# Chunk 0 of an attention and feed-forward kernel: second half of queries, values and scores in three rounded passes, loads by tiles, reordered exponentials

## The diff under test

Of chunk 0, queries of the second half (tokens 256 to 511), values of tiles 2 and 3 and scores of tiles 2 and 3 are computed in three rounded passes; ScalarE and VectorE make the high and low parts of the normed chunk for it, beside the float32 copy, and of those queries. The chunk is loaded in four DMAs of one tile each. On ScalarE the exponentials of tile 2 stand ahead of the third weight sum. The last tile's transposed probabilities go to two banks and are copied in two halves. TensorE turns the probabilities of tile 1 ahead of the values of tile 2.

```diff
--- before.py
+++ after.py
@@ -233,6 +233,7 @@
         lo_set = [sem(f"hid{n}_lo_set") for n in range(3)]
         ff_psum, ff_read = sem("ff_psum"), sem("ff_read")
         xT0_set, qT0_set = sem("xT0_set"), sem("qT0_set")
+        xT0_hi_set, xT0_lo_set, qT0_lo_set = sem("xT0_hi_set"), sem("xT0_lo_set"), sem("qT0_lo_set")
         v0_psum, v0_set = sem("v0_psum"), [sem(f"v0_set{i}") for i in range(3)]
         pT0_set = [sem(f"pT0_set{j}") for j in range(TT)]
         fT0_psum, fT0_hi_set, fT0_lo_set = sem("fT0_psum"), sem("fT0_hi_set"), sem("fT0_lo_set")
@@ -250,10 +251,10 @@
             eng.wait_ge(low_flag_set, stage + 1)
             eng.reg_load(flag, low_flag[0:1, stage:stage + 1].bitcast(i32))
 
-        def load_x0(eng, h):
-            eng.dma_start(x_tok[:, h * 2 * D:(h + 1) * 2 * D].rearrange("p (j d) -> p j d", j=2),
-                          x_in[0, h * H:(h + 1) * H, :].rearrange("(j p) d -> p j d", p=P)
-                          ).then_inc(x0_loaded[h], 16)
+        def load_x0(eng, j):
+
+            eng.dma_start(x_tok[:, j * D:(j + 1) * D], x_in[0, j * P:(j + 1) * P, :]
+                          ).then_inc(x0_loaded[j // 2], 16)
 
         def wait_piece(eng, n):
             eng.wait_ge(piece_loaded[n], 16)
@@ -316,6 +317,7 @@
 
             sources = dict(W_PARTS)
             load_x0(sp, 0)
+            load_x0(sp, 2)
             sp.dma_start(dense_raw[:, DT * D:2 * DT * D], ov_in).then_inc(dense_loaded, 16)
             for n in range(len(pieces)):
                 if n == FLAG_PIECES[1][0]:
@@ -558,23 +560,28 @@
                                ).then_inc(sum_eps_set, 1)
 
             def first():
+
                 copy(half_of(xT0, 0), two(main[0]), xT_psum, 1, xT0_set)
+                copy(half_of(xT_hi, 0), two(main[0]), xT_psum, 1, xT0_hi_set)
                 copy(half_of(qT0, 0), two(side[0]), q_psum, 1, qT0_set, scale=SCORE_SCALE)
                 copy(half_of(xT0, 1), two(main[1]), xT_psum, 2, xT0_set)
+                copy(half_of(xT_hi, 1), two(main[1]), xT_psum, 2, xT0_hi_set)
                 sum_low(1)
                 softmax_first(0)
                 softmax_first(1)
                 first_sum_eps(0)
-                copy(half_of(qT0, 1), two(side[1]), q_psum, 2, qT0_set, scale=SCORE_SCALE)
+                copy(half_of(qT_hi, 1), two(side[1]), q_psum, 2, qT0_set, scale=SCORE_SCALE)
                 copy(v0[:, 2 * D:3 * D], side[3][:, 0:D], v0_psum, 2, v0_set[1])
                 sum_low(2)
+                softmax_first(2)
                 sum_low(3)
-                softmax_first(2)
                 copy(pT0[:, TRI0[2]:TRI0[2] + 3 * P], pT0_bank[2][:, 0:3 * P], pT0_psum, 3, pT0_set[2])
                 copy(v0[:, 3 * D:4 * D], side[1][:, 0:D], v0_psum, 3, v0_set[2])
                 softmax_first(3)
                 first_sum_eps(1)
-                copy(pT0[:, TRI0[3]:TRI0[3] + 4 * P], pT0_bank[3][:, 0:4 * P], pT0_psum, 4, pT0_set[3])
+                copy(pT0[:, TRI0[3]:TRI0[3] + 2 * P], pT0_bank[3][:, 0:2 * P], pT0_psum, 4, pT0_set[3])
+                copy(pT0[:, TRI0[3] + 2 * P:TRI0[3] + 4 * P], main[3][:, 2 * P:4 * P], pT0_psum, 5,
+                     pT0_set[3])
                 set_flag(0)
                 copy(half_of(fT_hi, 0), two(main[2]), fT0_psum, 1, fT0_hi_set)
                 load_silu_table()
@@ -643,6 +650,7 @@
                 first_high(f, HT - 1)
 
             load_x0(act, 1)
+            load_x0(act, 3)
             act.dma_start(dense_raw[:, 0:DT * D], qk_in).then_inc(dense_loaded, 16)
             act.dma_start(scales[:, :], scales_in).then_inc(scales_loaded, 16)
             act.dma_start(w3_scale[:, :], w3_scale_in.partition_broadcast(P)).then_inc(scales_loaded, 16)
@@ -918,16 +926,18 @@
                 dve.tensor_copy(dst, src).then_inc(done, 1)
 
             def first():
-                dve.wait_ge(x0_loaded[0], 16)
+                dve.wait_ge(x0_loaded[0], 32)
                 norm_stats("x", 0, 0, x_tile)
                 add_eps("x", 0, 0)
-                dve.wait_ge(x0_loaded[1], 16)
+                dve.wait_ge(x0_loaded[1], 32)
                 tile_stats("x", 1, x_tile)
                 norm_apply("x", 0, 0, n_tile, x_tile)
                 tile_moments("x", 0, 1)
                 add_eps("x", 0, 1)
                 norm_apply("x", 0, 1, n_tile, x_tile)
                 sum_low(0)
+                low(half_of(xT_lo, 0), two(main[0]), half_of(xT_hi, 0), xT0_hi_set, 1, xT0_lo_set)
+                low(half_of(xT_lo, 1), two(main[1]), half_of(xT_hi, 1), xT0_hi_set, 2, xT0_lo_set)
                 copy(v0[:, 0:2 * D], side[2][:, :], v0_psum, 1, v0_set[0])
                 row_maxima(0, 0, scores0_bank[0])
                 row_maxima(0, 1, scores0_bank[1])
@@ -935,6 +945,8 @@
                 for j in (0, 1):
                     copy(pT0[:, TRI0[j]:TRI0[j] + (j + 1) * P], pT0_bank[j][:, 0:(j + 1) * P],
                          pT0_psum, j + 1, pT0_set[j])
+                low(half_of(qT_lo, 1), two(side[1]), half_of(qT_hi, 1), qT0_set, 2, qT0_lo_set,
+                    scale=SCORE_SCALE)
                 second_tile_stats(1)
                 norm_att_stats(0, 0)
                 row_maxima(0, 2, scores0_bank[2])
@@ -1294,44 +1306,69 @@
                 last.then_inc(done, 1)
 
             def first_queries(h):
+
                 pe.wait_ge(xT0_set, h + 1)
+                if h == 1:
+                    pe.wait_ge(dense_lo_set, 1)
+                    pe.wait_ge(xT0_lo_set, 2)
                 for e in range(DT):
                     for k in range(DT):
-                        last = pe.matmul(side[h][:, e * H:(e + 1) * H], col(dense_raw, 2 * k + e, P),
-                                         col(xT0, 2 * k + h, H), start=k == 0, stop=k == DT - 1)
+                        dst, start, stop = side[h][:, e * H:(e + 1) * H], k == 0, k == DT - 1
+                        if h == 0:
+                            last = pe.matmul(dst, col(dense_raw, 2 * k + e, P), col(xT0, 2 * k + h, H),
+                                             start=start, stop=stop)
+                        else:
+                            last = three_pass(dst, pair(dense_hi, dense_lo, (2 * k + e) * P, P),
+                                              pair(xT_hi, xT_lo, (2 * k + h) * H, H), start, stop)
                 last.then_inc(q_psum, 1)
 
             def first_values(t):
 
                 bank, c = ((side[2], 0), (side[2], D), (side[3], 0), (side[1], 0))[t]
                 for k in range(DT):
-                    last = pe.matmul(bank[:, c:c + D],
-                                     col(xT0, k * TT + t, P), col(dense_raw, DT + k, D),
-                                     start=k == 0, stop=k == DT - 1)
+                    dst, start, stop = bank[:, c:c + D], k == 0, k == DT - 1
+                    if t < 2:
+                        last = pe.matmul(dst, col(xT0, k * TT + t, P), col(dense_raw, DT + k, D),
+                                         start=start, stop=stop)
+                    else:
+                        last = three_pass(dst, pair(xT_hi, xT_lo, (k * TT + t) * P, P),
+                                          pair(dense_hi, dense_lo, (DT + k) * D, D), start, stop)
                 if t > 0:
                     last.then_inc(v0_psum, 1)
 
             def first_scores(j):
-                if j % 2 == 0:
-                    pe.wait_ge(qT0_set, j // 2 + 1)
+                if j == 0:
+                    pe.wait_ge(qT0_set, 1)
+                if j == 2:
+                    pe.wait_ge(qT0_lo_set, 1)
                 w = (j + 1) * P
                 for k in range(DT):
-                    last = pe.matmul(scores0_bank[j][:, 0:w], col(qT0, k * TT + j, P),
-                                     xT0[:, k * S:k * S + w], start=k == 0, stop=k == DT - 1)
+                    dst, start, stop = scores0_bank[j][:, 0:w], k == 0, k == DT - 1
+                    if j < 2:
+                        last = pe.matmul(dst, col(qT0, k * TT + j, P), xT0[:, k * S:k * S + w],
+                                         start=start, stop=stop)
+                    else:
+                        last = three_pass(dst, pair(qT_hi, qT_lo, (k * TT + j) * P, P),
+                                          pair(xT_hi, xT_lo, k * S, w), start, stop)
                 last.then_inc(scores_psum, 1)
 
             def first_probs_transposed(j):
                 pe.wait_ge(probs_set, j + 1)
+
                 for t in range(j + 1):
-                    last = pe.transpose(pT0_bank[j][:, t * P:(t + 1) * P],
+                    bank = main[3] if j == 3 and t >= 2 else pT0_bank[j]
+                    last = pe.transpose(bank[:, t * P:(t + 1) * P],
                                         probs0[:, TRI0[j] + t * P:TRI0[j] + (t + 1) * P], ident[:, :])
-                last.then_inc(pT0_psum, 1)
+                    if t == j or (j == 3 and t == 1):
+                        last.then_inc(pT0_psum, 1)
 
             def first_attend(j):
                 if j != 1:
```

(4 more changed lines are left out.)

## What the kernel has to compute

```python
def attn(x, qk, ov):                      # x: (8, 512, 256), qk, ov: (256, 256)
    scores = einsum('bsd,de,bte->bst', x, qk, x) / 16
    scores = where(tril(ones((S, S))), scores, -inf)
    return einsum('bst,btd,de->bse', softmax(scores), x, ov)

def ffn(x):                               # hidden size 1024
    h = silu(tlin(x, w1, s1)) * tlin(x, w2, s2)
    h = gelu(tlin(h, h1, s3)); h = gelu(tlin(h, h2, s4))
    return tlin(h, w3, s5)                # tlin(x, w, s) = (x @ w.T) * s

x = x + layernorm(attn(layernorm(x)))
x = x + layernorm(ffn(layernorm(x)))
```

## The kernel as it stood

| | before |
|---|---|
| time, median of 3 runs | 773.08 us (772.75 to 773.28) |
| time of the profiled execution | 773.04 us |
| span of its trace | 771.2 us |
| TensorE matmul busy | 762.6 us (99%) |
| VectorE, ScalarE, GpSimd busy | 552.5, 382.6, 112.8 us |
| share of TensorE in the chain of work that ended last | 97% |
| first product of chunk 0's first feed-forward layer | 27.93 us |
| first product of the loop's form, 512 columns (L1187) | 45.33 us |
| granted TensorE clock in 0 to 32 us | 1.00 of full speed |

### One profiled run, no edit

The page is one execution under the profiler, slowest core; times in us unless marked ns, Lnnn a source line. Parts: engine busy times, 40 slices in busy tenths (PEclk is TensorE's granted clock), DMA queues, the critical chain, the costliest instruction groups (busy, mean ns, idle before and its releaser), DMA issues.

```text
span 771.2 us, 11019 instructions
## 1 busy us (share of the span) xinstructions
PE 762.6 (99%) x3932; PEld 653.3 (85%) x3932; DVE 552.5 (72%) x1363; ACT 382.6 (50%) x618; POOL 112.8 (15%) x134
## 2 busy tenths in 40 slices
PE   8999999999999999999999999999999999999997
PEld 7888888888888888888888888888888888888886
DVE  5897885858778686877868688595885958946114
ACT  5786534654445634556336463364634655345331
POOL 4753011201011010110201102011020100101001
PEclk9999999999999999999999999999999999999999
DMA  9910010110100000010000100001000010000000
GB/s 338 378 56 0 1 55 4 48 33 28 28 28 31 24 27 27 27 54 0 27 27 27 54 0 27 27 27 54 0 27 27 27 55 0 0 0 27 1 1 29
DMA packets 18296, 31.95 MB, mean 41 GB/s; under 512 B 2016, under 2 KB 13920, under 8 KB 16864
## 3 DMA queue, kind: packets, MB, share of 16 engines
q1 hardware_dynamic: 17424, 30.83, 11.2%
q10 hardware_dynamic: 848, 0.80, 0.4%
HBM read 27.41 MB, written 4.22 MB: 41 GB/s over the span
## 4 chain that ended last, share of the span: by engine, by line
PE 97%; DVE 2%; issue 0%; DMA 0%; POOL 0%; POOLq 0%; ACT 0%; DVEq 0%
PE main L1187 60%; PE main L1156 13%; PE side L1082 4%; PE side L1081 4%; PE side L1080 4%; PE side L1204 4%; PE main L1204 3%; PE main L1379 1%; PE side L1335 1%; PE main L1319 1%; PE side L1300 0%; PE side L1308 0%; DMA x_tok<-in_x 0%; PE side L1379 0%; PE main L1292 0%
## 5 line engine op out<-in xcount | busy, mean ns | idle before, releaser
L1187 PE MATMUL main<-hid_hi,w 128*128 128x512 f32 x1024 | 398.8, 389 | 0.0
L1187 PE MATMUL main<-hid_lo,w 128*128 128x512 f32 x1024 | 398.8, 389 | 0.0
L1187 PEld LDWEIGHTS main<-hid_lo,w 128*128 128x128 f32 x1024 | 192.3, 188 | 39.2
L1187 PEld LDWEIGHTS main<-hid_hi,w 128*128 128x128 f32 x1024 | 192.3, 188 | 39.1
L498 ACT ACTIVATE hid_new<-main,scales 128x512 f32<-128x512 f32 x128 | 88.2, 689 | 212.6 <-PE main L1187 212.4
L665 DVE TENSOR_TENSOR hid_lo<-hid_new,hid_hi 128x512 fp32r<-128x512 f32 x128 | 94.3, 737 | 117.8 <-ACT hid_hi L498 116.9
L1156 PE MATMUL main<-fT_lo,w 128*128 128x512 f32 x224 | 87.2, 389 | 0.0
L498 ACT ACTIVATE hid_hi<-main,scales 128x512 fp32r<-128x512 f32 x128 | 87.2, 681 | 0.0
L1156 PE MATMUL main<-fT_hi,w 128*128 128x512 f32 x224 | 87.2, 389 | 0.0
L747 DVE STREAM_TRANSPOSE turned<-probs 32x96 f32<-32x96 f32 (+1 forms) x224 | 75.4, 336 | 11.0 <-ACT probs L507 7.9
L471 ACT ACTIVATE gated<-main,scales 128x512 f32<-128x512 f32 x56 | 38.7, 690 | 75.1 <-PE main L1156 75.1
(11 more groups left out here) (162 smaller groups left out, 1102.8 us busy)
## 6 DMA issues: line engine op xcount, KB each, us to landing
w_raw<-in_h SPq DMA_DIRECT2D x8, 1024.0 KB, 20.0
x_feat<-in_xT SPq DMA_DIRECT2D x7, 512.0 KB, 3.7
x_rows<-rows_kept SPq DMA_DIRECT2D x7, 512.0 KB, 3.4
x_tok<-in_x SPq DMA_DIRECT2D x7, 512.0 KB, 3.8
out<-y_tok SPq DMA_DIRECT2D x7, 512.0 KB, 2.9
w_raw<-in_w SPq DMA_DIRECT2D x3, 1024.0 KB, 10.5
n_tok<-in_x SPq DMA_DIRECT2D x6, 512.0 KB, 3.8
resid<-in_x SPq DMA_DIRECT2D x1, 512.0 KB, 11.6
```

What stands on the lines that cost most here:

```text
L1187: last = pe.matmul(main[o % 4][:, :], w_tile(f"h{n}", k, o * P, P), x, start=start, stop=stop)
```

## Forecast, written ahead of the run

TensorE was taken to bound the kernel after 28 us, other engines pacing chunk 0's attention before. TensorE's savings of 0.45, 0.45 and 0.65 made 1.55 us, of which 0.5 to 0.6 would remain: 772.5 us, range 771.3 to 773.5.

## Timing with the edit

New time over old: 1.0046, so close to no change.

| | before | after |
|---|---|---|
| time, median of 12 runs | 772.98 us | 776.89 us (774.08 to 777.45) |
| ratio after to before, 95% interval | | 1.0046 (1.0039 to 1.0054) |
| time of the profiled execution | 773.04 us | 776.37 us |
| span of its trace | 771.2 us | 774.2 us |
| TensorE matmul busy | 762.6 us | 762.6 us |

The change made the kernel slower by 3.9 us in the medians, 0.46%. The two profiled executions are 3.33 us apart, and nearly all of that, 3.23 us, is there before the scores of tile 0 start (15.88 against 12.65 us).

The account below looks back on a forecast made before the run.

Parts of the forecast that it names:

- The loads by tile start the first norm perhaps 0.4 us sooner: Start of chunk 0: loading by tile starts the first norm perhaps 0.4 us sooner, a start lost at ScalarE's weight-piece wait.
- ScalarE waits for the second weight piece until 12.71 whatever TensorE does: Chunk 0's attention: ScalarE waits until 12.71, sums the piece until about 14.6, only then runs exponentials of tiles 0 and 1.
- Rounded passes save 0.45 us on the queries, 0.45 on the values, 0.65 on the scores: TensorE in chunk 0: twelve passes take 1.44 us against 1.89 for four float32 products; all savings together 1.55 us.
- The postponed weight sum: ScalarE, third sum behind tile 2's exponentials: 1.91 us plus its read moves the copy from 22.51 to about 22.9; TensorE waits.
- the last product starts near 25.8: End of chunk 0's attention: splitting the last copy removes a 0.34 us wait and more; start near 25.8 instead of 26.32.
- the last exponentials: ScalarE, late in chunk 0's attention: work after tile 2's copy is packed, so these come only 0.3 us sooner.
- A gain of 0.5 to 0.6 us reaches the end: Whole kernel: of TensorE's 1.55 us saving in chunk 0, 0.5 to 0.6 us remains, giving 772.5 us.
- TensorE never pauses after the first 28 us: After chunk 0's attention: TensorE runs without pause, its 97% of the chain of waits untouched by the change.
- The strongest way to the other side: Tile 2's maxima stay behind VectorE's added work, the postponed sum delays the copy by 1 us: 774.1 us; slower given 0.05.

## Afterwards

### Why the prediction was wrong

The forecast was 772.5 us in a range of 771.3 to 773.5, and the kernel took 776.89 us against 772.98, 0.46% more. The main cause is the order and number of the first loads. With the chunk loaded in four DMAs in place of two, the 256 KB query-key matrix stands third in ScalarE's queue; it landed at 8.73 us in place of about 5.7, ScalarE's list and TensorE waited for it, and TensorE's clock was halved after the idle stretch. With the two loads of before put back and all else of the change kept, the kernel took 772.89 us, against 773.15 of the kernel before; with the loads by tiles alone it took 774.74.

- *The loads by tile start the first norm perhaps 0.4 us sooner, which is lost later.* This is the step that failed: what the new loads do to the loads behind them was put at nothing, without a reason. The statistics did start 0.35 us sooner (3.62 in place of 3.97), but the forecast looked at the chunk alone and at nothing that is issued behind it. The first queries' products started at 10.44 in place of 8.69 us: 1.75 us. They then took, up to the next task, 3.27 us in place of 1.80: 1.47 us. The two add to 3.22, and the first scores came 3.23 us late, of 3.33 us between the two profiled executions; the medians are 3.9 us apart.
- *Why the matrix is late.* It is issued only 0.39 us later, and before the change it had about 1.2 us to spare. Two things are seen. The DMA engines moved less, 209 GB/s from 4 to 5 us against 408. And once the weight pieces, 8 KB rows, are on the other queue, both queues move about equally many packets (57 and 59 from 6 to 7 us), but 0.31 MB against 0.09 MB, so what is not in by then comes slowly. With the weight pieces held back the matrix took 4.9 us from issue to landing in place of 7.05. With the matrix issued ahead of tile 3 it landed at 5.0 us and tile 3 was the late one. The Trainium skill, in DMA: Bandwidth & Descriptors, section Queues, rings and completion order, says that each DMA engine takes turns between its queues packet by packet; the equal packet counts from 6 us on agree; earlier, with both queues in use, they were not equal (80 and 121 from 4 to 5 us before). What the runs leave open is why the engines moved less: in all six traces with four tile loads it was 96 to 298 GB/s from 4 to 5 us, in the two with two loads 408 and 416, with packets of about the same size (2 KB).
- *The clock.* The forecast did not reckon with a fall of it. In the traces the granted clock stayed at 1.00 after idle stretches of 1.18 and 1.66 us and was 0.50, 1.2 GHz, after 2.57 and 3.05 us. With 14 filler products in place of 3 ahead of the queries, and the matrix no sooner, it stayed at 1.00, the four products took 1.97 us and the kernel 775.16: 1.7 us for the clock. The rounded passes are no part of it, since the clock fell before TensorE had run one. By the Trainium skill, TensorE: Matmul & The Clock Gate, Part 1, the half rate is the resting state and TensorE's activity lifts it; the run with the filler products agrees.
- *ScalarE's list.* The rounding of the matrix stood ahead of the copy that the queries need. With the two copies moved ahead of it, the matrix as late as ever, TensorE idled for 1.18 us and the kernel took 773.97: 2.9 us back, the clock's part among it. So most of the loss could be avoided with the late matrix as it is. About 1 us stayed: the second weight piece came at 13.72 us in place of 12.71.
- *ScalarE waits for the second weight piece until 12.71 whatever TensorE does, and the early start is lost there.* This time is not fixed, as it hangs on the loads too. With the two loads put back the piece was in when ScalarE came to it at 12.04 us, and the first exponentials ran at 14.05 in place of 14.61.
- *Rounded passes save 0.45 us on the queries, 0.45 on the values, 0.65 on the scores.* Right in kind, but too large. The forecast set 1.89 us, the duration of a record, against passes counted from start to start; from its start to the next task the group took 1.73 us before (13.96 to 15.69). With twelve passes in 1.44 us that leaves an estimate of 0.3 us on the queries and 0.3 on the values. The scores of tiles 2 and 3 took 2.6 us in place of 3.0 with the two loads put back, so 0.4. That is about 1.0 us in place of 1.55. It did not matter, as other engines set the pace.
- *The postponed weight sum makes TensorE wait for the copy of tile 2's turned probabilities near 22.9, and the last product starts near 25.8.* Right, once the two loads are put back: the copy ran at 22.62, TensorE waited 1.10 us, and the last product started at 25.88 in place of 26.32. One part of the way there was wrong: the last exponentials came 0.8 us sooner (23.28 in place of 24.05) and not 0.3.
- *A gain of 0.5 to 0.6 us reaches the end.* Not so even without the loads. The attention ended 0.44 us sooner, and all of it was gone when the loop began (45.31 against 45.33 us): VectorE paused for 0.53 us in the norm of the attention's second half, with its inputs there, and TensorE waits for that norm ahead of its transposes of the second half, which started at 35.34 us against 35.35. The forecast's premise that TensorE never pauses after the first 28 us was wrong: before the change it waited there for VectorE, for 0.16 us. What fills the gap is not settled.
- *The strongest way to the other side was the postponed sum, with 774.1 us.* It was another one, the loads; the sum cost no more than the forecast itself allowed.

The size of the loss varies from run to run: ten of the 12 runs of the changed kernel took 776.0 to 777.5 us at a mean granted clock of 0.996 or 0.997, two took 774.1 and 774.9 at 0.998. With the loads by tiles alone three of seven runs took 776.7 us or more. A fall of the clock in some executions and not in others fits this, but only one execution of each kernel has a trace, and the mean clock alone does not tell: the trace with the matrix ahead of tile 3 shows the half clock for 3 us at a mean of 0.998. One of the 39 runs of the kernel before beside the experiments took 776.19 us at 0.996 too. So of the 3.9 us the loads by tiles alone account for 1.6 in the medians, though the rest of the change costs nothing without them; why the full change is slow more often was not tried.

### What to carry to other kernels

Before splitting an early load, list everything that is issued behind it on both queues and who waits for it: a load issued just ahead of the bulk traffic can land microseconds late (here 3 us), though it is issued only 0.4 us later. On an engine that works in order, keep the entry that waits for the most uncertain DMA behind the work that is ready, and bridge a long TensorE wait (here 2.57 us) with filler products, since it was followed by products at half the clock. A gain inside a serial prologue has to be followed to the point where the steady loop begins: here 0.44 us were gone 18 us later.

### What the runs showed of the hardware

- With the weight pieces on one of two DMA queues, both got about equal packet counts, not equal bytes, from 6 us on: before, 49 packets each from 6 to 7 us, with 0.40 MB on SyncE's and 0.01 MB on ScalarE's queue.
- With four tile loads in place of two at the start, the DMA engines moved 96 to 298 GB/s from 4 to 5 us in six traces, against 408 and 416 in two. The cause is open.
- A 256 KB load took 4.4 us from issue to landing before, 7.05 as third in its queue with the weight pieces on the other (6.6 to 7.6 in four traces), 4.9 in the same place without them (one trace), and 3.8 as second in its queue with four tile loads (one trace).
- TensorE's granted clock was 1.00 after idle stretches of 1.18 and 1.66 us and 0.50 after 2.57 and 3.05. In the changed kernel it stood at 0.50 from 10.4 to 13.4 us, and four float32 products of 256 columns took 3.44 us in it against 1.97.
- VectorE's 0.53 us gap between the aggregate of the norm and the addition behind it came in every trace with the changed computation and in neither of the two with the old one.
